# Cross-attention and routed experts on eight cores: new instruction orders on four engines, new PSUM banks and fillers

### What is the reference?

```python
x = x + attention(layernorm(x), ctx)                # 16 heads of 8, 64 context rows
y = layernorm(x)
x_norm = y * rsqrt(mean(y * y) + EPS) * norm_w
q = (x_norm @ wq).reshape(B, T, 8, 2, 128)
sim = einsum('bthpd,hkpd->pbthk', q, keys)          # two lists of 32 per routing head
s1, i1 = top_k(sim[0], 16)
s2, i2 = top_k(sim[1], 16)
all_scores = s1[..., :, None] + s2[..., None, :]
final_scores, pk = top_k(all_scores, 16)            # 16 of 1024 experts per routing head
hidden = gelu(einsum('btd,bthkd->bthk', x_norm, expert_down[final_idx]))
hidden = hidden * relu(final_scores)
x = x + einsum('bthk,bthkd->btd', hidden, expert_up[final_idx])
```

### Which lines change?

The lists of calls of TensorE, ScalarE, GpSimd and VectorE have a new order, `SUMMED` follows VectorE's list, nearly every product has another bank, and the fillers stand at other products, 16 in all where there were 9. TensorE's list sets `attend(3, 1)` and `attend(3, 0)` apart from those of tile 2 and from each other, and starts `fold_keys` later. VectorE's `add_kept` calls of tiles 1 and 2 alternate in another pattern. The set of calls is the same on every engine. The new orders of ScalarE and GpSimd are not printed. New branches for `MERGES` and `LIFTED` are left out below: both are empty, so no instruction comes from them. Most of `PLACES` is left out too, and of the lists of TensorE and VectorE the parts are shown that the text speaks of.

```diff
--- before.py
+++ after.py
-SUMMED = [[3, 2, 0, 1], [1, 3, 2, 0], [3, 0, 1, 2], [1, 2, 0, 3]]
+SUMMED = [[3, 0, 2, 1], [1, 3, 2, 0], [3, 1, 0, 2], [3, 2, 0, 1]]
...
 KEEP_WARM = {
-    ('kept', 3, 1): 1, ('kv', 0): 4, ('q', 0): 1, ('scores', 0, 0): 2, ('sims', 1): 0, ('y', 2): 1,
+    ('hidden', 2, 0): 1, ('kv', 0): 1, ('norm', 1): 2, ('pairs', 0, 1): 1, ('pairs', 0, 3): 1, ('proj', 1): 1,
+    ('q', 0): 1, ('q', 1): 1, ('q', 2): 3, ('scores', 0, 0): 1, ('simsT', 0, 0): 1, ('simsT', 1, 1): 1, ('y', 1): 1,
 }
 
...
 PLACES = {
-    ('attn', 0): 2, ('attn', 1): 2, ('attn', 2): 5, ('attn', 3): 4, ('attnT', 0): 4, ('attnT', 1): 2,
...
+    ('attn', 0): 1, ('attn', 1): 3, ('attn', 2): 6, ('attn', 3): 1, ('attnT', 0): 1, ('attnT', 1): 1,
...
-            warm_up(); project_kv(0); project_kv(1); turn_y(0); turn_y(1); project_q(0); project_q(1); score(0)
-            turn_y(2); score(1); project_q(2); turn_scores(0, 0); fold_keys(0); turn_scores(0, 1); fold_keys(1)
-            attend(0, 0); attend(0, 1); score(2); turn_scores(1, 1); turn_y(3); turn_attn(0); turn_scores(1, 0)
-            project_q(3); project_out(0); turn_fold(); attend(1, 1); attend(1, 0); turn_norm(0); score(3)
-            similarities(0); turn_attn(1); turn_scores(2, 1); turn_scores(2, 0); project_out(1); turn_scores(3, 1)
-            hidden(0, 0); attend(2, 1); turn_scores(3, 0); attend(2, 0); turn_norm(1); attend(3, 0); attend(3, 1)
-            turn_attn(2); turn_sims(0, 1); similarities(1); project_out(2); turn_attn(3); pair(0, 5); turn_sims(0, 0)
-            project_out(3); pair(0, 4); turn_norm(2); lower(0, 5); lower(0, 4); similarities(2); hidden(0, 1)
-            pair(0, 3); pair(0, 2); hidden(1, 1); turn_sims(1, 0); lower(0, 3); turn_sims(1, 1); lower(0, 2)
...
-            pair(3, 1); gather(2, 1, 7); gather(2, 1, 4); lower(3, 4); pair(3, 2); gather(1, 1, TOTAL); lower(3, 1)
-            pair(3, 0); gather(1, 0, TOTAL); gather(1, 1, 4); gather(1, 0, 4); lower(3, 2); lower(3, 0); pair(3, 3)
-            mix(2, 0); mix(2, 1); mix(1, 1); lower(3, 3); gather(3, 1, 4); gather(3, 0, 4); gather(3, 1, 7)
-            gather(3, 0, 7); gather(3, 1, TOTAL); gather(3, 0, TOTAL); mix(1, 0); mix(3, 1); mix(3, 0)
+            warm_up(); project_kv(0); project_kv(1); turn_y(0); turn_y(1); project_q(0); score(0); project_q(1)
+            turn_y(2); project_q(2); turn_scores(0, 0); score(1); turn_scores(0, 1); attend(0, 0); attend(0, 1)
+            score(2); fold_keys(0); turn_attn(0); turn_y(3); fold_keys(1); project_out(0); project_q(3)
+            turn_scores(1, 1); turn_fold(); turn_scores(1, 0); attend(1, 1); turn_norm(0); score(3); similarities(0)
+            attend(1, 0); turn_scores(2, 1); turn_scores(3, 1); turn_attn(1); turn_scores(2, 0); project_out(1)
+            turn_scores(3, 0); attend(2, 1); attend(2, 0); turn_norm(1); turn_sims(0, 1); hidden(0, 0); turn_attn(2)
+            similarities(1); project_out(2); pair(0, 5); attend(3, 1); pair(0, 4); attend(3, 0); turn_norm(2)
+            turn_sims(1, 1); lower(0, 5); turn_attn(3); turn_sims(0, 0); similarities(2); lower(0, 4); project_out(3)
+            pair(0, 3); pair(0, 0); hidden(2, 1); lower(0, 3); turn_sims(2, 1); hidden(0, 1); lower(0, 0); pair(0, 6)
...
+            lower(1, 0); pair(3, 3); lower(3, 4); mix(2, 0); pair(3, 2); lower(3, 3); mix(2, 1); gather(1, 0, TOTAL)
+            gather(1, 0, 4); lower(3, 2); pair(3, 0); pair(3, 1); gather(1, 1, 4); gather(1, 1, TOTAL); lower(3, 0)
+            mix(1, 0); lower(3, 1); gather(3, 1, 7); mix(1, 1); gather(3, 0, 7); gather(3, 0, 4); gather(3, 0, TOTAL)
+            gather(3, 1, 4); gather(3, 1, TOTAL); mix(3, 0); mix(3, 1)
...
-            find_first(1, 0); add_kept(0, 2); find_first(2, 1); find_rest(1, 1); add_kept(0, 0); sort(3, 1)
-            find_first(2, 0); sort(3, 0); find_rest(2, 1); add_kept(0, 1); find_rest(2, 0); mask(2, 6); mask(1, 7)
-            add_kept(2, 3); gate(0, 1); gate(0, 0); add_kept(2, 0); find_first(3, 1); find_rest(1, 0)
-            find_rest(3, 1); finish(0); add_kept(2, 1); find_first(3, 0); add_kept(1, 1); add_kept(2, 2)
-            add_kept(1, 3); mask(2, 7); add_kept(1, 2); find_rest(3, 0); add_kept(1, 0); gate(2, 1); gate(2, 0)
-            mask(3, 6); add_kept(3, 1); gate(1, 1); add_kept(3, 2); add_kept(3, 0); mask(3, 7); add_kept(3, 3)
-            gate(1, 0); gate(3, 1); gate(3, 0); finish(2); finish(1); finish(3)
+            find_first(1, 1); add_kept(0, 0); scale_attended(3); find_rest(1, 1); add_kept(0, 2); find_first(2, 1)
+            add_kept(0, 1); find_rest(2, 1); find_rest(1, 0); sort(3, 0); find_first(2, 0); sort(3, 1)
+            find_rest(2, 0); mask(2, 6); gate(0, 0); gate(0, 1); add_kept(2, 3); mask(1, 7); mask(2, 7); finish(0)
+            find_first(3, 0); add_kept(2, 1); add_kept(2, 0); add_kept(1, 1); find_first(3, 1); add_kept(2, 2)
+            find_rest(3, 1); add_kept(1, 3); add_kept(1, 2); find_rest(3, 0); gate(2, 0); add_kept(1, 0); gate(2, 1)
+            mask(3, 6); add_kept(3, 3); gate(1, 0); add_kept(3, 2); mask(3, 7); gate(1, 1); add_kept(3, 0)
+            add_kept(3, 1); finish(2); finish(1); gate(3, 0); gate(3, 1); finish(3)
```

More of the change, by code:

```diff
@@ L59 @@
 TOTAL = -1
+MERGES = {}
+LIFTED = []
 COL_WK = 0
@@ L87 @@
 PLACES = {
-    ('attn', 0): 2, ('attn', 1): 2, ('attn', 2): 5, ('attn', 3): 4, ('attnT', 0): 4, ('attnT', 1): 2,
[L89 to L106, removed]
+    ('attn', 0): 1, ('attn', 1): 3, ('attn', 2): 6, ('attn', 3): 1, ('attnT', 0): 1, ('attnT', 1): 1,
+    ('attnT', 2): 5, ('attnT', 3): 3, ('fold',): 0, ('hidden', 0, 0): 0, ('hidden', 0, 1): 0, ('hidden', 1, 0): 0,
@@ new lines @@
+    ('hidden', 1, 1): 0, ('hidden', 2, 0): 6, ('hidden', 2, 1): 4, ('hidden', 3, 0): 7, ('hidden', 3, 1): 3,
+    ('kept', 0, 0): 0, ('kept', 0, 1): 1, ('kept', 1, 0): 1, ('kept', 1, 1): 1, ('kept', 2, 0): 0,
+    ('kept', 2, 1): 1, ('kept', 3, 0): 1, ('kept', 3, 1): 5, ('kv', 0): 0, ('kv', 1): 1, ('norm', 0): 6,
+    ('norm', 1): 5, ('norm', 2): 0, ('norm', 3): 1, ('out', 0): 2, ('out', 1): 4, ('out', 2): 0, ('out', 3): 0,
+    ('pairs', 0, 0): 6, ('pairs', 0, 1): 6, ('pairs', 0, 2): 2, ('pairs', 0, 3): 2, ('pairs', 0, 4): 4,
@@ new lines @@
+    ('pairs', 0, 5): 6, ('pairs', 0, 6): 4, ('pairs', 1, 0): 4, ('pairs', 1, 1): 0, ('pairs', 1, 2): 2,
+    ('pairs', 1, 3): 4, ('pairs', 1, 4): 6, ('pairs', 1, 5): 4, ('pairs', 1, 6): 2, ('pairs', 2, 0): 4,
+    ('pairs', 2, 1): 6, ('pairs', 2, 2): 2, ('pairs', 2, 3): 4, ('pairs', 2, 4): 0, ('pairs', 2, 5): 6,
+    ('pairs', 3, 0): 2, ('pairs', 3, 1): 6, ('pairs', 3, 2): 4, ('pairs', 3, 3): 6, ('pairs', 3, 4): 2,
+    ('pairs', 3, 5): 6, ('probs', 0, 0): 1, ('probs', 0, 1): 0, ('probs', 1, 0): 2, ('probs', 1, 1): 6,
@@ new lines @@
+    ('probs', 2, 0): 3, ('probs', 2, 1): 6, ('probs', 3, 0): 5, ('probs', 3, 1): 0, ('proj', 0): 7, ('proj', 1): 4,
+    ('proj', 2): 2, ('proj', 3): 1, ('q', 0): 4, ('q', 1): 5, ('q', 2): 0, ('q', 3): 1, ('scores', 0, 0): 6,
+    ('scores', 0, 1): 2, ('scores', 1, 0): 4, ('scores', 1, 1): 6, ('scores', 2, 0): 2, ('scores', 2, 1): 4,
+    ('scores', 3, 0): 4, ('scores', 3, 1): 0, ('sim_w',): 0, ('sims', 0): 2, ('sims', 1): 3, ('sims', 2): 0,
+    ('sims', 3): 0, ('simsT', 0, 0): 1, ('simsT', 0, 1): 1, ('simsT', 1, 0): 2, ('simsT', 1, 1): 2,
@@ L107 @@
+    ('simsT', 2, 0): 1, ('simsT', 2, 1): 5, ('simsT', 3, 0): 0, ('simsT', 3, 1): 1, ('y', 0): 2, ('y', 1): 3,
+    ('y', 2): 4, ('y', 3): 6,
 }
@@ L211, in xattn_peer_kernel, with kept_home @@
                     homes[t, h] = sb(f"kept{t}_{h}", [P, EXPERTS])[:]
+        def kept_home(t, h):
+            return kept_dve(t) if h == TOTAL else homes[t, h]
         geluT = sb("geluT", [P, TILES, 2, BANK])
@@ L262, in xattn_peer_kernel @@
         kept_summed = sems("kept_summed")
+        merged = {(t, n): sem(f"merged{t}_{n}") for t in MERGES for n in range(len(MERGES[t]))}
+        peak_found = {ts: sem(f"peak_found{ts[0]}_{ts[1]}") for ts in LIFTED}
+        shifted = {ts: sem(f"shifted{ts[0]}_{ts[1]}") for ts in LIFTED}
         outer_ready = {(t, h): sem(f"outer_ready{t}_{h}") for t in range(TILES) for h in OUTER[t]}
@@ L279, in xattn_peer_kernel, with merges_into, kept_ready, was_drained @@
         products = {}
+        def merges_into(t, h, end):
+            return [n for n in range(end) if MERGES[t][n][0] == h]
+        def kept_ready(engine, t, h, end=None):
+            into = merges_into(t, h, len(MERGES[t]) if end is None else end) if t in MERGES else []
+            if into:
+                engine.wait_ge(merged[t, into[-1]], 16)
+            elif h == TOTAL:
+                was_drained(engine, "lowered", t, SUMMED[t][-1])
+            elif h in OUTER[t]:
+                engine.wait_ge(masked[t, h], 1)
+            else:
+                was_drained(engine, "lowered", t, h)
+        def was_drained(engine, *name):
+            p = products[name]
+            engine.wait_ge(p.done, p.drains)
         block = stack.enter_context(nc.Block())
@@ L372, in turn_scores @@
```

(108 more changed lines are left out.)

4 lines of the change are left out of this document (removed).

### What did one profiled run look like?

The page is one execution under the profiler, slowest core; times in us unless marked ns, Lnnn a source line. Parts: engine busy times, 40 slices in busy tenths (PEclk is TensorE's granted clock), DMA queues, the critical chain, the costliest instruction groups (busy, mean ns, idle before and its releaser), DMA issues.

```text
span 92.8 us, 1928 instructions; the slowest of 8 cores (90.5 to 92.8 us)
## 1 busy us (share of the span) xinstructions
PE 86.1 (93%) x569; PEld 63.1 (68%) x574; DVE 76.8 (83%) x311; ACT 61.1 (66%) x96; POOL 62.1 (67%) x115
## 2 busy tenths in 40 slices
PE   4999789999999999899889999999999999999990
PEld 1355359795999777295447978658546676898990
DVE  1259994887989938979989999999999999999741
ACT  2206145362929457999999999999997989640000
POOL 1064000047799959969999999999999999990000
PEclk9999999999997557999999999999999999999999
DMA  1988997000000000000000000000000000000011
GB/s 35 175 232 270 298 286 284 11 0 0 4 0 7 0 0 0 7 0 0 0 4 0 7 0 0 0 0 0 0 28 11 0 0 0 0 0 0 0 35 57
DMA packets 2282, 4.06 MB, mean 44 GB/s; under 512 B 224, under 2 KB 1632, under 8 KB 2144
## 3 DMA queue, kind: packets, MB, share of 16 engines
q1 hardware_dynamic: 1984, 3.54, 12.9%
q10 hardware_dynamic: 288, 0.40, 2.3%
HBM read 3.67 MB, written 0.26 MB: 42 GB/s over the span
## 4 chain that ended last, share of the span: by engine, by line
PE 66%; DMA 11%; ACT 8%; DVE 6%; issue 6%; SPq 2%; ACTq 0%
PE psum L448 11%; DMA wqT<-in_wqT 11%; PE psum L483 10%; PE psum L392 8%; PE psum L458 8%; PE psum L438 6%; PE psum L496 6%; PE psum L421 4%; PE psum L375 4%; ACT below L632 3%; DVE cands_rest L901 2%; PE psum L407 2%; PE psum L365 1%; DVE next_best L905 1%; DVE scores L931 1%
## 5 line engine op out<-in xcount | busy, mean ns | idle before, releaser
L632 ACT ACTIVATE below<-psum,cut 128x1024 bf16<-128x1024 f32 x26 | 28.7, 1148 | 3.2 <-PE psum L448 3.0
L931 DVE SCALAR_TENSOR_TENSOR scores<-psum,scores 128x1024 f32<-128x1024 f32 x16 | 19.4, 1218 | 0.9 <-PE psum L458 0.6
L448 PE MATMUL psum<-spread,simsT 128*128 128x512 f32 x52 | 18.5, 453 | 0.7 <-issue 0.4
L458 PE MATMUL psum<-below,below_ident 128*128 128x512 bf16 x47 | 14.4, 382 | 1.3 <-ACT below L632 0.9
L448 PEld LDWEIGHTS psum<-spread,simsT 128*128 128x128 f32 x52 | 8.7, 195 | 5.0 <-DVE scores L931 1.1
L686 POOL TENSOR_TENSOR rstd<-var_eps,neg_half 128x1 f32<-128x1 f32 x4 | 2.2, 552 | 11.9 <-DVE var_eps L810 11.9
L762 POOL TENSOR_TENSOR probsT<-probsT,kept 128x1024 f32<-128x1024 f32 x4 | 9.5, 2382 | 0.1
L438 PEld LDWEIGHTS psum<-xnT,downT 128*128 128x128 f32 x64 | 8.2, 191 | 1.2 <-issue 0.5
L438 PE MATMUL psum<-xnT,downT 128*128 128x128 f32 x64 | 8.6, 277 | 0.0
L392 PEld LDWEIGHTS psum<-v_blocks,probsT 128*128 128x128 f32 x64 | 8.2, 207 | 0.2 <-issue 0.2
L392 PE MATMUL psum<-v_blocks,probsT 128*128 128x18 f32 x64 | 8.4, 273 | 0.0
(11 more groups left out here) (97 smaller groups left out, 185.9 us busy)
## 6 DMA issues: line engine op xcount, KB each, us to landing
wqT<-in_wqT SPq DMA_DIRECT2D x1, 1024.0 KB, 9.8
spread_f<-in_spread SPq DMA_DIRECT2D x1, 512.0 KB, 10.7
downT<-in_downT SPq DMA_DIRECT2D x1, 512.0 KB, 12.0
up<-in_up SPq DMA_DIRECT2D x1, 512.0 KB, 11.6
x_in<-in_x SPq DMA_DIRECT2D x2, 128.0 KB, 4.5
keysT<-in_keysT SPq DMA_DIRECT2D x1, 256.0 KB, 6.3
out<-spread_f SPq DMA_DIRECT2D x4, 64.0 KB, 1.9
for_kv<-in_for_kv ACTq DMA_DIRECT2D x1, 195.5 KB, 3.1
```

The costliest lines, as they stand in the source:

```text
L448: mm = pe.matmul(ps[:, s * BANK:(s + 1) * BANK], simsT[:, t, h, :], spread[:, s * BANK:(s + 1) * BANK], start=True, stop=False, skip_group ...
L458: mm = pe.matmul(bank(b + s), below_ident[:], below[:, b // 2, s * BANK:(s + 1) * BANK], start=False, stop=True, skip_group_check=True)
L632: nc.scalar.activation(below[:, p.bank // 2, :], p.ps[:], ACT.Relu, scale=-1.0, bias=cut[:, t, h:h + 1]).then_inc(below_ready[p.bank // 2], 1)
L931: ins = nc.vector.scalar_tensor_tensor(total, p.ps[:], 0.0, total, ALU.max, ALU.add)
```

### How fast was the old version?

| | |
|---|---|
| time, median of 3 runs | 94.33 us (94.29 to 95.06) |
| profiled execution: time, span of its slowest core | 94.58 us, 92.8 us |
| spans of the eight cores | 90.5 to 92.8 us |
| busy in the span: TensorE, weight loads | 86.1 us (93%), 63.1 us (68%) |
| busy: VectorE, ScalarE, GpSimd | 76.8 us (83%), 61.1 us (66%), 62.1 us (67%) |
| chain that ended last: TensorE, DMA, ScalarE, VectorE | 66%, 11%, 8%, 6% |

### What was predicted before the run?

The prediction took TensorE to bound the kernel. From 94.3 us it took 1.7 us off for the clock and added 0.6 us for fillers, with VectorE's sums and the tail at 0, giving 93.2 us, from 91.8 to 94.8 us.

### Did it help?

Run time went up by 1.9%.

The changed kernel takes 96.45 us (96.39 to 96.51, 4 runs) against 94.58 us (94.29 to 95.06, 4 runs): a ratio of 1.019, 95% interval 1.014 to 1.024. It is slower by nearly 2%; 93.2 us had been forecast, with 94.8 us as the upper end. The profiled execution took 96.41 us. Medians are of all executions; ratios and intervals leave out those more than 1.5% above the fastest of the same kernel and those in which one die lags at a lower clock.

The account below looks back on a forecast made before the run.

Parts of the forecast that it names:

- The bound: Whole kernel: TensorE bounds it, busy 86.1 of 92.8 us, its own work being most of the late chain of waits.
- The clock, minus 1.7 us: Attend products of tiles 2 and 3 set apart keep TensorE's clock high; 1.7 of a possible 2.3 us counted.
- The fillers, plus 0.6 us: Seven more fillers on TensorE, 1.5 us if all lie on the path, put at about 0.6 us.
- VectorE, 0: VectorE's alternating sums leave its work the same, counted as 0.
- The tail, 0: At the end, 24 mixing products and the last gathers keep their length, counted as 0.
- The slower side: Clock still falls at transposes replacing attend products, all seven added fillers paid: 95.9 us; slower by over 1% had 0.15.

### Why was the prediction wrong?

The prediction took 1.7 us off for a clock that would no longer fall, added 0.6 us for more fillers, counted VectorE's new order as nothing, and came to 93.2 us. The changed kernel took 96.45 us, 1.9% above the kernel before.

**The main cause: the new orders make two kinds of late core, and neither was in the sum.** The first kind comes from VectorE's order around the gates of tile 0. The mask of tile 2, head 6, comes up in the same moment as a pass of GpSimd over 1,024 columns and takes 3.0 us instead of 1.3; the gates stand behind it, and TensorE, whose next bank they hold, is idle for 1.6 us on every core. Right after, 4 of 8 cores lose the clock and end at 93.3 to 93.6 us instead of 91.8 to 92.0. With only the two gates moved ahead of the mask no core lost the clock there, undisturbed cores came down to 91.1 to 91.5 us, and the time from 96.45 to 95.81 us. The second kind is the slow start. With one filler ahead of the keys and values, where four had stood, some cores run TensorE at half pace up to 13.9 us and end at 94.6 us, and one such core is enough, since the time is that of the slowest. With the four fillers back no core did so in the profiled execution.

Both kinds end within 1.3 us of each other, so removing either leaves the other: 95.8 us with the stall alone removed, 96.5 us with the slow start alone removed by the old four fillers. One execution with the gates first had no core of either kind and took 93.74 us, below the kernel before; it is a single one.

**The bound.** "TensorE bounds the kernel" was read from its busy share, 86.1 of 92.8 us, and from the chain of the slowest core, on which the clock had fallen. It does not hold for the cores that the forecast took as its goal. On the three cores of the kernel before that kept the clock (0, 1 and 6) GpSimd has 44 to 45% of the chain and TensorE 27 to 31%. From the chain view of core 6 before (start us, us, what):

```profile
23.54 1.91 POOL scores L744
...
50.05 3.79 POOL scores L744 x2
```

In the new order VectorE carries the chain from 29 to 58 us. Without the eight fillers in the middle, 1.8 us less work on TensorE, the kernel took 96.34 us instead of 96.45, and undisturbed cores stayed at 92.0 and 92.6 us. The chain of one slow core tells what bounds that core in that order, and not what will bound the others, or a new order in which VectorE is 83% busy itself.

**The clock, minus 1.7 us.** That the fall at 28 to 36 us would go was right: five cores had it, none has it now. That it went because the `attend` products were set apart is not shown, as no run puts them together again, and core 6 of the kernel before ran the same sixteen of them in 1.92 us and kept its clock. That this would bring the slowest core down towards 90.5 us was the step that failed. 90.5 us was the end of an undisturbed core in the old order; in the new one it is 91.8 us. And the clock fell elsewhere: on four cores at 60 to 64 us, behind the idle time of 1.6 us, and on one at 15 to 19 us. The prediction had set aside 0.6 us for clock loss that stays or moves. The slowest core came to 94.6 us, 1.8 us above the 92.8 of before and not 1.7 below.

**The fillers, plus 0.6 us.** The eight in the middle cost nothing that can be measured, where 0.6 us was put on the seven more in all. The seven were a net number: three had been taken away ahead of the keys and values, and the sum did not look at what those had done. Without them one core of the profiled execution is 2.3 to 2.5 us late at its first attend product. With them back the first attend product starts up to 1.1 us later than on the cores that start fast without them, and the time is 96.50 us. The added fillers at the first queries were not tested by themselves.

**VectorE, 0.** "Its work stays the same" holds for the instructions, 311 both times, and not for their length. VectorE's busy time rose from 76.8 to 78.5 us on the slowest cores, and 1.7 us is what this one mask had grown by. This mask took its 3.0 us because of what GpSimd did at that moment, and a new order changes just that.

**The tail, 0.** Behind the last gather the old order has 24 mixing products, 2.69 us of the chain, and the new one 16, 2.04 us. So the tail did not keep its length; no run shows whether the 0.65 us came off the time.

**The slower side.** 95.9 us was given for the case that the clock still falls, as transposes stand where the attend products stood, and all seven added fillers are paid. The size was near by luck: the clock did fall, but 30 us later and behind a wait for VectorE, and the fillers in the middle were not paid.

**The meeting of mask and pass, and the start.** The page "GPSIMD Engine Reference" of the Trainium skill, section 1 (Specifications), has GpSimd share its SBUF interfaces with VectorE, with contention for VectorE instructions with two SBUF inputs. The trace agrees: the mask reads its scores twice from SBUF and goes from 1.27 to 2.99 us, while the gates, with one input in PSUM, run beside the same kind of pass at 0.65 us each. The page "Trainium Architecture — The Big Picture" of the Trainium skill, section "What this means for kernel authors", calls it an exclusive lock, not a split of bandwidth. That agrees too: the mask ends 1.09 us after GpSimd's pass, whether it came up 1.90 us before the end of the pass or, with the gates moved ahead of it, 0.70 us before. The page "TensorE: Matmul & The Clock Gate" of the Trainium skill, section "What's actually happening", says that TensorE starts in its lower state, that activity releases it, and that the moment differs between runs. Here it differs between the cores of one execution: core 0 was released by 6.3 us and core 7 at about 13.9 us.

**What stays open.** Undisturbed cores end at 91.1 to 91.5 us with the gates first, and most of them at 90.0 to 91.0 us in the kernel before. VectorE has 48 to 49% of the chain of such a core then; that this makes the difference is argued, not shown. Why about half of the cores lose the clock behind the stall, and others with the same 1.6 us of idle time do not, is open as well. Why the slow start lasts 3 us longer in the new order than in the old one with as few fillers (13.9 against 10.5 and 10.9 us) was not tested. Whether slow start and stall are the whole loss could not be shown: with three fillers ahead of the first transposed y and the gates first the times spread from 94.9 to 96.5 us.

### What carries over to other kernels?

On eight cores read the slowest core by kind: compare undisturbed cores with undisturbed ones, then count the cores that lost the clock or started slow, because removing one kind may only hand the time to the next. Read the chain on an undisturbed core as well as on the slowest. Where a second engine is nearly as busy as the first (here 83 and 93%), follow its list too: look for large SBUF passes of VectorE and GpSimd that would meet, and keep short results that another engine waits for ahead of them. A filler at the start is to be judged by the pace of the products behind it on every core, not by its own length.

### What did the runs show of the hardware?

- A VectorE pass of 1,024 columns with both inputs in SBUF and a GpSimd pass take turns: 2.99 us when they start together, 1.27 us alone. It works in the other direction as well: with the gates first, two small GpSimd operations behind the pass took 1.46 us while the mask ran, and 0.21 us each elsewhere.
- TensorE may run at half pace at the start while the granted clock column reads 1.00: a filler took up 0.43 us against 0.21, up to 13.9 us. In the execution without the middle fillers the column did show it on one core, 0.50 from 8 to 12 us.
- The granted clock fell to 1.2 GHz for part of 60 to 68 us on 15 of 32 cores that had been idle for 1.6 us just before, and on none of 32 without that idle time.
- It also fell where the profile counts no idle time ahead of it: on core 4 of the kernel before from about 29.3 us, with TensorE busy in every half microsecond from 28 to 30 us.
